# Stores that lag one step more, modulation rows on groups of 32 partitions, and a first stage that also prepares the first attention

## The chip, the cores and the metric

The kernel runs on one core of one Trainium2 chip. A core has TensorE (PE), VectorE (DVE), ScalarE (ACT), GpSimd (POOL) and the DMA queues, of which SyncE (SP) issues most here. The metric is the device time of one execution in microseconds; smaller is better. Before the change it is 1664.45 us, the median of 3 runs (1663.61 to 1664.72).

## What is computed

Two transformer layers on x of shape (2, 512, 512), in float32. Each half of a layer is modulated: from a small vector c come six rows per batch element (shift, scale and gate, twice), the gates kept at least 0.25 from zero.

```python
def _L0_ffn_ref(x, router_w, router_b, router_bias, ew1, eb1, ew2, eb2, ew3, eb3, sw1, ...):   # layer 0, second half
    ...  # softmax over 16 experts, 2 of 4 groups kept, the best 2 experts of each row taken: gate
    def step(y, p):                                    # each expert
        w1, b1, w2, b2, w3, b3, ge = p
        h = jax.nn.silu(xt @ w1 + b1) * (xt @ w2 + b2)
        return (y + ge[:, None] * (h @ w3 + b3), None)
    ...  # plus a shared expert of width 256
...
x = L0_attn_x
mod = (_silu(L0_c) @ L0_wmod).reshape(L0_c.shape[0], 6, 1, -1)
sa, ca, ga, sb, cb, gb = (mod[:, 0], mod[:, 1], mod[:, 2], mod[:, 3], mod[:, 4], mod[:, 5])
ga = (2 * (ga >= 0) - 1) * jnp.maximum(jnp.abs(ga), 0.25)
gb = (2 * (gb >= 0) - 1) * jnp.maximum(jnp.abs(gb), 0.25)
h = _layernorm(x, axis=-1) * (1 + ca) + sa
x = x + ga * _L0_attn_ref(h, ...)      # 32 heads of 128, 8 key heads, rotary, causal softmax
h = _layernorm(x, axis=-1) * (1 + cb) + sb
x = x + gb * _L0_ffn_ref(h, ...)       # experts
mod = (_silu(L1_c) @ L1_wmod)...       # layer 1: the same with its own modulation,
...                                    # attention of 32 heads of 16, and a projection with 8 low-rank experts
```

## The kernel before, in words

The program is a row of stages. Each is a block in which the five engines run their own lists of instructions, written by hand and tied by semaphores. At a stage's end its semaphores are cleared and all engines meet at a barrier (`semaphores`, lines 80 to 93). A product of float32r operands is split: each operand has a high and a low part, and three products are added (`three_passes`, lines 96 to 101). Plain float32 products show in the trace as two records each, called passes here.

**First stage** (`build`, line 1970 on). SP loads c, the first four tiles of x, modulation pieces 0 and 1 (four chunks each, `wmod_first`), the other four tiles of x, then pieces 2 to 5. VectorE takes the layer norm's statistics and normalises tiles of both batch elements (`dve_stats`, lines 260 to 291); PE makes the modulation rows (`pe_rows`, lines 147 to 157: per piece four products of a weight of 2 columns, `silu_c`, with a chunk of 512 columns), turns the first two into columns (`pe_columns`), and transposes the normalised tiles (line 335). ScalarE applies shift and scale (line 319) and writes the high part (line 343), VectorE the low part (line 299). Then PE makes pieces 2 to 5 one after the other, VectorE copies each row out (line 174), makes the gates (lines 191 to 194) and the last columns (lines 184 and 185). SP stores the gates to DRAM and waits for that store.

**First attention** (`layer0_attention`, line 430 on). Weights come in chunks of 128x512 through a ring `a_raw` of four buffers: SP loads a chunk (line 529), ScalarE copies its high part (line 658), GpSimd subtracts for the low part (line 542), which frees the buffer. The first chunks are a key weight, a query weight and two halves of a value weight; PE's first products (line 99 on) need the first. VectorE's rotation (lines 729 and 731) reads a table loaded at the stage's start.

**Slots** (`layer0_experts`, line 967 on). Rows sorted by expert stand in 32 slots of 128 rows. Step s on PE: the products up for slot s+1 (`up_group`: L1129 with the owner rows, an indicator made by GpSimd, then L1132), a transpose of the hidden rows of s (L1141), of the input rows of s+2 (L1119), and the product down for s (L1147). ScalarE: silu of a slot (L1216), the copy of turned inputs (L1207), the copy of y (`take_y`, L1187) into a ring of three, `ys` (the names `e_prod` and `y` in rows are its tiles). GpSimd in step s: the owner rows of slot s, then the store of y for s-2, in one list:

```python
            for s in range(STEPS0):
                if s >= 2:
                    pool.wait_ge(s_["h_mm"], s - 1)
                pool.tensor_copy(owners[:, s % 2, :], ...)
                if s >= 2:
                    store(s - 2)
```

`store` waits for ScalarE's copy of that y. The owner rows of s+1 thus stand behind the store of s-2. SP loads modulation chunks of layer 1 beside the slots' inputs. After the last slot PE makes the six modulation rows of layer 1, GpSimd gathers each token's two result rows by 16 indirect DMAs (L1064), and VectorE copies modulation rows and adds the gathered rows, weighted, into y (L1261), in turns.

**Second attention** has 32 heads of 16 padded to 32. Its product with the values (L1544) works on four heads, each with its own 32 output partitions.

## Time and profile before

| | us |
|---|---|
| median of 3 runs | 1664.45 |
| the profiled execution, whole | 1661.59 |
| its span in the trace | 1659.5 |
| first stage, until attention's first product | 51.43 |
| first attention, until its last addition | about 821 |
| slot loop | 975.7 to 1151.6 |
| modulation, gathers and additions after it | 1151.6 to 1187 |
| PE busy over the span | 1396.4 (84%) |
| DVE, ACT, POOL busy | 884.0, 793.7, 497.7 |

The busy shares are means over stages with different limits. Line numbers L... are those of the kernel before. "Idle" stands in brackets behind an instruction, with the engine, tile and line that ended it. PEclk is the clock that TensorE was granted, 1.00 being 2.4 GHz.

### The profile page before, as it was taken

What the parts mean: (1) busy time and instruction counts of PE and PEld (TensorE: products, weight loads), DVE (VectorE), ACT (ScalarE), POOL (GpSimd) and SP (SyncE); (2) the same over time, 40 slices, a digit from 0 to 9 for tenths busy, and PEclk for the clock granted to TensorE, in tenths of its full rate; (3) what the DMA queues carried; (4) which work ended last, traced back from release to release, by engine and by line L of the source; (5) the groups of instructions that cost most, each with busy time, mean ns of one, the idle gap of its engine ahead of it and who ended that gap; (6) DMA issues with size and microseconds to landing.
All of it is one profiled execution on the core that took longest, in us unless ns stands there. A gap on an engine that the chain in (4) does not pass through costs nothing. (4 is left out here: it accounts for less than half of the span.)

```text
span 1659.5 us, 22497 instructions
## 1 busy us (share of the span) xinstructions
PE 1396.4 (84%) x7532; PEld 1019.4 (61%) x7532; DVE 884.0 (53%) x2383; ACT 793.7 (48%) x1794; POOL 497.7 (30%) x488
## 2 busy tenths in 40 slices
PE   6689999999999989999875997878369677777678
PEld 2578788877887878877755444543158333333567
DVE  6466666766666666666645501011753555553344
ACT  3366766766666675766641222121041455554131
POOL 0552433534244242433200311112445111112340
PEclk9899999999999999999995999899679999998879
DMA  5220100101011010150006634333500000000201
GB/s 203 83 55 16 45 14 7 52 13 47 12 37 34 7 51 1 45 196 21 1 1 224 255 120 142 124 108 106 161 1 1 1 2 1 2 1 26 70 7 45
DMA packets 51955, 97.03 MB, mean 58 GB/s; under 512 B 7261, under 2 KB 15725, under 8 KB 51843
## 3 DMA queue, kind: packets, MB, share of 16 engines
q1 hardware_dynamic: 46003, 78.76, 14.5%
q0 software_dynamic: 5120, 16.78, 2.8%
q8 instruction: 62, 1.02, 0.3%
q14 instruction: 50, 0.41, 0.1%
q10 hardware_dynamic: 720, 0.06, 0.0%
HBM read 72.51 MB, written 23.08 MB: 58 GB/s over the span
## 5 line engine op out<-in xcount | busy, mean ns | idle before, releaser
L549 POOL TENSOR_TENSOR a_turned<-a_by_cos,a_by_sin 128x512 f32<-128x512 f32 x80 | 103.0, 1288 | 406.1 <-DVE a_by_sin L731 406.1
L689 ACT ACTIVATE a_probs<-a_probs,a_negmax 128x128 f32<-128x128 f32 (+3 forms) x256 | 143.1, 559 | 125.0 <-DVE a_negmax L748 123.8
L1643 DVE CUSTOM_DVE_ANT_0 banks<-banks,shade 128x128 f32<-128x128 f32 (+3 forms) x256 | 117.1, 525 | 85.8 <-PE banks L1523 85.8
L748 DVE CUSTOM_DVE_ANT_0 a_probs<-banks,shade 128x128 f32<-128x128 f32 (+3 forms) x256 | 124.4, 486 | 69.8 <-PE banks L101 66.4
L697 ACT ACTIVATE a_probs<-a_probs,a_rsum 128x128 f32<-128x128 f32 (+3 forms) x256 | 140.8, 550 | 0.0
L764 DVE TENSOR_TENSOR a_pt_lo<-banks,a_pt_hi 128x512 fp32r<-128x512 f32 x160 | 105.3, 681 | 33.7 <-ACT a_pt_hi L704 32.9
L1591 ACT ACTIVATE a_probs<-banks 128x512 f32<-128x512 f32 (+1 forms) x192 | 85.5, 533 | 73.7 <-PE banks L1534 73.7
L731 DVE TENSOR_TENSOR a_by_sin<-a_plain,a_table 64x512 f32<-64x512 f32 x160 | 119.2, 745 | 2.2
L99 PE MATMUL banks<-a_wo_hi,a_o_hi 128*128 128x512 f32 x256 | 106.4, 416 | 15.0 <-issue 15.0
L555 POOL TENSOR_TENSOR a_qk_lo<-a_turned,a_qk_hi 128x512 fp32r<-128x512 f32 x80 | 105.4, 1320 | 25.1 <-ACT a_qk_hi L674 25.1
L758 DVE RECIPROCAL a_rsum<-a_rowsum 128x1 f32<-128x1 f32 x256 | 42.0, 164 | 121.3 <-ACT a_probs L689 118.1
L624 PE MATMUL banks<-ident,a_probs 128*128 128x128 f32 x640 | 90.4, 276 | 15.2 <-ACT a_probs L697 15.2
L1677 POOL TENSOR_SCALAR_AFFINE_SELECT a_probs<-a_probs 128x512 f32<-128x512 f32 x64 | 39.8, 634 | 210.3 <-ACT a_probs L1591 210.3
L99 PE MATMUL banks<-h_hi_attention,a_wq_hi 128*128 128x512 f32 x256 | 101.7, 397 | 0.0
L101 PE MATMUL banks<-a_wo_hi,a_o_lo 128*128 128x512 f32 x256 | 100.9, 394 | 0.0
L100 PE MATMUL banks<-a_wo_lo,a_o_hi 128*128 128x512 f32 x256 | 100.6, 393 | 0.0
L100 PE MATMUL banks<-h_lo_attention,a_wq_hi 128*128 128x512 f32 x256 | 100.6, 393 | 0.0
L101 PE MATMUL banks<-h_hi_attention,a_wq_lo 128*128 128x512 f32 x256 | 100.5, 393 | 0.0
L704 ACT ACTIVATE a_pt_hi<-banks 128x512 fp32r<-128x512 f32 x160 | 88.8, 581 | 8.3 <-PE banks L624 8.3
L729 DVE TENSOR_TENSOR a_by_cos<-a_plain,a_table 128x512 f32<-128x512 f32 x80 | 68.0, 850 | 45.6 <-ACT a_plain L665 39.8
L624 PEld LDWEIGHTS banks<-ident,a_probs 128*128 128x128 f32 x640 | 73.6, 141 | 26.0 <-ACT a_probs L697 19.2
L99 PE MATMUL banks<-a_qk_hi 128*128 128x128 f32 (+3 forms) x256 | 80.5, 315 | 4.5 <-POOL a_qk_lo L555 4.5
(315 smaller groups left out, 3407.0 us busy)
## 6 DMA issues: line engine op xcount, KB each, us to landing
a_raw<-in_chunks SPq DMA_DIRECT2D x72, 256.0 KB, 2.6
rows_in<-a_nought SPq DMA_DIRECT2D x64, 128.0 KB, 1.9
w<-in_w SPq DMA_DIRECT2D x16, 512.0 KB, 8.1
xs<-rows_in SPq DMA_DIRECT2D x32, 256.0 KB, 2.6
rows_out<-e_prod POOLq DMA_DIRECT2D x32, 256.0 KB, 2.7
wmod_first<-in_wmod SPq DMA_DIRECT2D x24, 256.0 KB, 7.1
w<-in_w SPq DMA_DIRECT2D x16, 256.0 KB, 9.0
k<-in_l_chunks SPq DMA_DIRECT2D x16, 256.0 KB, 4.7
```

The lines of the kernel that those rows point to most:

```text
L99: pe.matmul(out, lh, rh, start=start, stop=False)
L100: pe.matmul(out, lh, rl, start=False, stop=False)
L101: return pe.matmul(out, ll, rh, start=False, stop=stop)
L549: pool.tensor_tensor(turned[:, n % 2, :], by_cos[:, :], by_sin[:, :], ALU.add).then_inc(s_["roped"], 1)
L555: pool.tensor_tensor(qk[1][:, s % 2, x, :], turned[:, n % 2, :], qk[0][:, s % 2, x, :].bitcast(F32), ALU.subtract).then_inc(s_["qk_done"], 1)
L624: mm = pe.transpose(turn_banks[n % 2][:, h * P:(h + 1) * P], probs[:, unit_of(s, u) % 2, h, j * P:(j + 1) * P], g.ident[:, :])
L689: act.activation(p_, p_, ACT.Exp, scale=-1.0, bias=negmax[:, n % ring:n % ring + 1], accum_out=rowsum[:, n % ring:n % ring + 1]).then_inc( ...
L697: act.activation(p_, p_, ACT.Copy, scale=rsum[:, n % ring:n % ring + 1]).then_inc(s_["normed"], 1)
L731: last = dve.tensor_tensor(by_sin[z:z + half, :], plain[a:a + half, n % 2, :], table[a:a + half, 1, :], ALU.mult)
L748: dve.tensor_tensor_reduce(out=probs[:, unit % 2, h, 0:w], in0=score_banks[n % 3][:, 0:w], in1=g.shade[:, TT * P - w:], scale=-1.0, scalar ...
L764: dve.tensor_tensor(pt[1][:, n % 2, :], turn_banks[n % 2][:, :], pt[0][:, n % 2, :].bitcast(F32), ALU.subtract).then_inc(s_["pt_done"], 1)
L1643: dve.tensor_tensor_reduce(out=unmasked, in0=unmasked, in1=g.shade[:, TT * P - w:], scale=-1.0, scalar=-NEG, op0=ALU.add, op1=ALU.min, acc ...
```

## The change

1. The store of y lags three steps behind the owner rows, not two.
2. In `Modulation`, `silu_c` is widened to 32 columns per chunk (cleared by VectorE first, columns 2 to 31 are zero), and each piece's rows go to a group of 32 PSUM partitions of one bank: pieces 0 and 1 together, then 2 to 5 together. One copy per set takes the rows out; four transposes serve two pieces. The gates are worked on 64 partitions.
3. In the first stage VectorE makes the first modulation columns between the norm's two batch elements, and the low parts of batch 0 inside the second's statistics. ScalarE takes the second root behind its first operation of batch 0.
4. Attention's weight ring, first four chunks, rotary table, and the split of the first two chunks move into the first stage (`FirstWeights`). The gate store is waited for later: by VectorE at attention's start and by SP before it is read. The ring's semaphores and tiles live in the scope around both stages, so one more scope with semaphores ends after attention.
5. After the slots VectorE makes both sets of rows first, then adds.

```diff
     def act(self, act):
         act.wait_ge(self.c_in, 16)
-        act.activation(self.silu_c[:, :, :], self.c[:, :, :], ACT.Silu).then_inc(self.silu, 1)
+        act.wait_ge(self.cleared, 1)
+        act.activation(self.silu_c[:, :, 0:B], self.c[:, :, :], ACT.Silu).then_inc(self.silu, 1)
-    def pe_rows(self, pe, ns):
-        for n in ns:
-            if n == 0:
-                pe.wait_ge(self.silu, 1)
-            pe.wait_ge(self.w_in[n], 16 * KT)
-            if n >= 2:
-                pe.wait_ge(self.row_out, n - 1)
-            for k in range(KT):
-                mm = pe.matmul(self.row_banks[n % 2][0:B, :], self.silu_c[:, k, :], self.pieces[n][:, k, :],
-                               start=(k == 0), stop=(k == KT - 1))
-            mm.then_inc(self.row_mm, 1)
+    def pe_rows(self, pe, which):
+        pe.wait_ge(self.silu, 1)
+        for n in self.SETS[which]:
             pe.wait_ge(self.w_in[n], 16 * KT)
+        for k in range(KT):
+            for at, n in enumerate(self.SETS[which]):
+                mm = pe.matmul(self.row_banks[which][at * self.EACH:(at + 1) * self.EACH, :], self.silu_c[:, k, :],
+                               self.pieces[n][:, k, :], start=(k == 0), stop=(k == KT - 1))
+        mm.then_inc(self.row_mm, 1)
...
     def dve_gates(self, dve, gate):
-        link, raw = self.link, self.row[0:B, 2:4, :]
+        link, raw = self.link, self.row[0:2 * self.EACH, 1, :]
...
+        for n in range(2):
+            own = slice(n * self.EACH, n * self.EACH + B)
+            link(dve.scalar_tensor_tensor(out=gate[0:B, n, :], in0=self.sign[own, :], scalar=-1.0,
+                                          in1=self.row[own, 1, :], op0=ALU.add, op1=ALU.mult))
...
+class FirstWeights:
+    RAW, SPLIT = 4, 2
...
+    def load(self, sync):
+        for c in range(self.RAW):
+            sync.dma_start(self.raw[:, c, :], self.srcs[c]).then_inc(self.raw_in[c], 16)
+        sync.dma_start(self.table[:, :, :], self.rope).then_inc(self.table_in, 16)
+    def high(self, act, c):
+        hi, _, src = self.views(c)
+        act.wait_ge(self.raw_in[c], 16)
+        act.activation(hi, src, ACT.Copy).then_inc(self.raw_hi, 1)
+    def low(self, pool, c):
+        hi, lo, src = self.views(c)
+        pool.wait_ge(self.raw_hi, c + 1)
+        pool.tensor_tensor(lo, src, hi.bitcast(F32), ALU.subtract).then_inc(self.split, 1)
...
 (attention, SP)
-            sync.dma_start(table[:, :, :], rope).then_inc(table_in, 16)
             for c, (_, (what, which, of)) in enumerate(weights):
-                if c >= RAW:
-                    sync.wait_ge(s_["split"], c - RAW + 1)
+                if c < RAW:
+                    continue
+                sync.wait_ge(s_["split"], c - RAW + 1)
...
 (attention, VectorE)
-            dve.wait_ge(table_in, 16)
+            dve.wait_ge(begun.table_in, 16)
+            dve.wait_ge(g.stored, 16)
...
 (slots, GpSimd)
-                if s >= 2:
-                    store(s - 2)
-            store(STEPS0 - 2)
-            store(STEPS0 - 1)
+                if s >= YS:
+                    store(s - YS)
+            for s in range(STEPS0 - YS, STEPS0):
+                store(s)
...
 (after the slots, VectorE)
-            for n in range(6):
-                mod.dve_rows(dve, (n,))
-                if n == 3:
-                    mod.dve_columns(dve, 0)
-                if n >= 2:
-                    add(n - 2)
+            mod.dve_rows(dve, 0)
+            mod.dve_columns(dve, 0)
+            mod.dve_rows(dve, 1)
+            for t in range(2):
+                add(t)
+            mod.dve_gates(dve, g.gate1)
             mod.dve_columns(dve, 1)
-            mod.dve_gates(dve, g.gate1)
-            for t in range(4, NT):
+            for t in range(2, NT):
                 add(t)
...
 (first stage)
-            gate = ph.enter_context(nc.sbuf_tensor("gate_first", [B, 2, D], F32))
+            gate = g.y[0:B, 0:2, :]
...
                 norm.load(sync, range(TT, NT))
+                begun.load(sync)
                 for n in range(2, 6):
...
-                sync.wait_ge(mod.chain, 6)
-                sync.dma_start(a["gate0"], gate[0:B, :, :]).then_inc(stored, 16)
-                sync.wait_ge(stored, 16)
+                sync.wait_ge(mod.chain, 7)
+                sync.dma_start(a["gate0"], gate).then_inc(g.stored, 16)
...
+                pool.wait_ge(norm.normed, NT)
+                for c in range(begun.SPLIT):
+                    begun.low(pool, c)
...
-                norm.act(act, roots_first=True)
+                norm.act(act, root_at=1)
+                for c in range(begun.SPLIT):
+                    begun.high(act, c)
...
-                norm.dve_stats(dve)
-                mod.dve_rows(dve, (0, 1))
-                mod.dve_columns(dve, 0)
-                norm.dve_split(dve)
-                mod.dve_rows(dve, (2, 3))
+                mod.dve_clear(dve)
+                def modulate():
+                    mod.dve_rows(dve, 0)
+                    mod.dve_columns(dve, 0)
+
+                norm.dve_stats(dve, split=True, between=modulate)
+                norm.dve_split(dve, (1,))
+                mod.dve_rows(dve, 1)
                 mod.dve_gates(dve, gate)
-                mod.dve_rows(dve, (4, 5))
                 mod.dve_columns(dve, 1)
```

GpSimd's list in the slots, before: `e_owners` are the owner rows, `rows_out` the stored results, and the first row is the scatter of the inputs.

```order
L1040 DMA rows_in<-h_rows,s_index 4096x512 x16
L1051 COPY e_owners<-s_is_owner 16x128 x3
L1046 DMA rows_out<-e_prod 128x512
L1051 COPY e_owners<-s_is_owner 16x128
L1046 DMA rows_out<-e_prod 128x512
```

And the same place after the change:

```order
L1080 DMA rows_in<-h_rows,s_index 4096x512 x16
L1091 COPY e_owners<-s_is_owner 16x128 x4
L1086 DMA rows_out<-e_prod 128x512
L1091 COPY e_owners<-s_is_owner 16x128
L1086 DMA rows_out<-e_prod 128x512
```

Four owner copies now stand ahead of the first store, and every later one follows a store that is one step older.

VectorE's list in the first stage before, from the second batch element's statistics on (`n_xn` are the normalised tiles, `m_row` the modulation rows, `h_lo_attention` the low parts):

```order
L273 BN_STATS n_stats<-x_first 128x6 x4
L276 BN_AGGR n_mv<-n_stats 128x2 x4
L279 TENSOR_SCALAR n_var<-n_mv 128x4
L283 RECIPROCAL n_rstd<-n_std 128x4
L285 TENSOR_TENSOR n_fix<-n_rstd 128x4
L286 TENSOR_TENSOR n_fix<-n_fix,n_var 128x4
L287 TENSOR_SCALAR n_fix<-n_fix 128x4
L288 TENSOR_TENSOR n_rstd<-n_rstd,n_fix 128x4
L290 TENSOR_SCALAR n_xn<-x_first,n_mv,n_rstd 128x512 x4
L174 COPY m_row<-banks 2x512 x2
L184 COPY mod<-banks 128x16
L185 TENSOR_SCALAR mod<-mod 128x8
```

After the change, from the first modulation rows on:

```order
L176 COPY m_row<-banks 64x512
L185 COPY mod<-banks 128x8
L186 TENSOR_SCALAR mod<-banks 128x8
L277 BN_STATS n_stats<-x_first 128x6 x4
L280 BN_AGGR n_mv<-n_stats 128x2 x4
L283 TENSOR_SCALAR n_var<-n_mv 128x4
L303 TENSOR_TENSOR h_lo_attention<-n_hf,h_hi_attention 128x512 x4
L287 RECIPROCAL n_rstd<-n_std 128x4
```

The modulation moved from behind the second statistics to ahead of them, and four of the eight low parts stand between the variance and the root's reciprocal.

VectorE's list after the last slot, before (`w<-banks` are modulation rows, `y<-w,s_gate,y` the weighted additions):

```order
L174 COPY w<-banks 2x512 x3
L1261 SCALAR_TENSOR_TENSOR y<-w,s_gate,y 128x512 x2
L174 COPY w<-banks 2x512
L184 COPY mod<-banks 128x16
L185 TENSOR_SCALAR mod<-mod 128x8
L1261 SCALAR_TENSOR_TENSOR y<-w,s_gate,y 128x512 x2
```

And after the change:

```order
L176 COPY w<-banks 64x512
L185 COPY mod<-banks 128x8
L186 TENSOR_SCALAR mod<-banks 128x8
L176 COPY w<-banks 128x512
L1302 SCALAR_TENSOR_TENSOR y<-w,s_gate,y 128x512 x4
L191 TENSOR_SCALAR w<-w 64x512
```

The first addition now stands behind both copies of rows, where it stood behind three of six.

## Rows read from the trace of the kernel before

**Rows 1.** Windows by stage: length, busy us (x instructions) per engine, PEclk, DMA.

```profile
975.70:1151.60 175.90, 140.90 (x537) 86.93 (x536) 18.55 (x64) 39.58 (x95) 24.99 (x61) 0.97 0.36 122
1151.60:1187.00 35.40, 22.26 (x66) 5.19 (x65) 19.90 (x30) 0.60 (x1) 18.06 (x17) 0.85 0.49 146
```

**Rows 2.** Waits in 980 to 1150: total us, times, longest.

```profile
POOL rows_out L1046 <- ACT e_prod L1187: 143.3, 29, 8.4
...
PE banks L1129 <- POOL e_owners L1051: 33.1, 29, 1.3
```

**Rows 3.** Timeline of one slot step: start, us, engine, line, op [idle before <-releaser].

```profile
1009.85 0.69 PE L1129 MATMUL banks<-e_own_rows,e_owners 16*128 16x256 f32 x2 [1.13 <-POOL e_owners L1051]
...
1013.05 1.12 PE L1147 MATMUL banks<-w,own_w 128*128 x2
...
1014.43 0.54 POOL L1046 DMA_DIRECT2D rows_out<-e_prod  x1 [4.64 <-ACT e_prod L1187]
1014.97 0.28 POOL L1051 COPY e_owners<-s_is_owner 16x128 f32<-16x128 f32 x1
...
1015.30 0.69 PE L1129 MATMUL banks<-e_own_rows,e_owners 16*128 16x256 f32 x2 [1.13 <-POOL e_owners L1051]
```

**Rows 4.** Timeline of TensorE in the loop's first step.

```profile
978.27 0.69 PE L1129 MATMUL banks<-e_own_rows,e_owners 16*128 16x256 f32 x2
...
982.52 0.69 PE L1129 MATMUL banks<-e_own_rows,e_owners 16*128 16x256 f32 x2
```

**Rows 5.** Windows of two stretches of the slot loop.

```profile
1050.00:1066.00 16.00, 12.53 (x51) 7.62 (x49) 1.75 (x6) 3.77 (x9) 2.44 (x6) 1.00 0.40 138
1066.00:1081.00 15.00, 12.49 (x37) 7.95 (x37) 1.17 (x4) 2.51 (x6) 1.62 (x4) 0.77 0.33 121
```

**Rows 6.** DMA issues in 980 to 1150: count, size, us to landing.

```profile
rows_out<-e_prod POOLq DMA_DIRECT2D x30, 256.0 KB, 2.7
```

**Rows 7.** Timeline after the slot loop.

```profile
1176.83 1.56 POOL L1064 DMA_INDIRECT w<-rows_out,s_index  x1 [0.30 <-issue]
...
1179.55 5.89 DVE L1261 SCALAR_TENSOR_TENSOR y<-w,s_gate,y 128x512 f32<-128x512 f32 x8
...
1186.96 3.75 PE L211 MATMUL banks<-gate,pick 2*128 2x512 f32 x4 [12.70 <-PEq L86]
```

**Rows 8.** DMA issues in 1140 to 1215.

```profile
w<-rows_out,s_index POOLq DMA_INDIRECT x16, 3.7
```

**Rows 9.** Timeline of TensorE in the second attention.

```profile
1366.01 1.06 PE L1544 MATMUL banks<-a_probs,v 128*32 128x512 f32 x8
```

**Rows 10.** Timeline of the first stage and attention's start, by start.

```profile
10.42 9.68 PE L155 MATMUL banks<-wmod_first,m_silu_c 128*2 128x512 f32 x16 [10.42 <-DMA wmod_first<-in_wmod]
13.70 2.73 DVE L273 BATCH_NORM_STATS2 n_stats<-x_first 128x6 f32<-128x512 f32 x4 [2.63 <-DMA x_first<-in_x]
...
18.32 1.92 DVE L290 TENSOR_SCALAR n_xn<-x_first,n_mv,n_rstd 128x512 f32<-128x512 f32 x4
...
22.57 1.45 ACT L319 ACTIVATE n_hf<-banks,mod 128x512 f32<-128x512 f32 x2 [5.29 <-PE banks L335]
...
27.03 13.89 PE L155 MATMUL banks<-wmod_first,m_silu_c 128*2 128x512 f32 x32
...
27.32 1.45 ACT L319 ACTIVATE n_hf<-banks,mod 128x512 f32<-128x512 f32 x2
...
42.35 0.17 DVE L185 TENSOR_SCALAR mod<-mod 128x8 f32<-128x8 f32 x1
44.03 0.35 SPq L523 DMA_DIRECT2D a_table<-in_rope  x1
...
51.43 0.80 PE L99 MATMUL banks<-h_hi_attention,a_wk_hi 128*128 128x512 f32 x1 [9.32 <-POOL a_wk_lo L542]
```

**Rows 11.** Windows around a norm's 16 transposes.

```profile
1206.00:1210.00 4.00, 3.64 (x16) 3.28 (x16) 4.00 (x8) 2.41 (x4) 0.00 (x0) 0.50 0.01 4
1210.00:1214.00 4.00, 0.04 (x1) 0.00 (x0) 3.93 (x11) 2.56 (x5) 0.00 (x0) 0.93 0.00 0
```

More of the change, by code:

```diff
@@ new lines, in pe_columns, with dve_rows @@
+    def pe_columns(self, pe, which):
+        own, wide = self.turned(which), 2 * self.EACH
+        pe.wait_ge(self.row_out, which + 1)
+        for j in range(KT):
+            mm = pe.transpose(self.col_banks[which][:, j * wide:(j + 1) * wide],
+                              self.row[own, which, j * P:(j + 1) * P], self.g.ident[own, own])
+        mm.then_inc(self.cols, 1)
+    def dve_rows(self, dve, which):
+        own = slice(0, len(self.SETS[which]) * self.EACH)
+        dve.wait_ge(self.row_mm, which + 1)
+        dve.tensor_copy(self.row[own, which, :], self.row_banks[which][own, :]).then_inc(self.row_out, 1)
@@ L265, in dve_stats @@
             tiles = range(b * TT, (b + 1) * TT)
+            if b and between is not None:
+                between()
             if self.gate is not None:
@@ L314, in act @@
         for b in range(B):
-            if not roots_first:
+            if b and root_at is None:
                 self.act_root(act, b)
             for k in range(KT):
+                if b == 0 and k == root_at:
+                    self.act_root(act, 1)
                 act.wait_ge(self.turned, b * KT + k + 1)
@@ L469, in layer0_attention @@
         weights = weight_order(first, rest)
+        assert tuple(w for _, w in weights[:RAW]) == begun.ORDER
         MM = ("PROJ", "V", "OUT")
@@ L515, in with_weights @@
         def with_weights(pieces):
-            items = [(at, 1, part, op) for at, part, op in pieces] + [(at, 0, "split", w) for at, w in weights]
+            items = [(at, 1, part, op) for at, part, op in pieces] + [(at, 0, "split", w) for at, w in weights[begun.SPLIT:]]
             return [x[2:] for x in sorted(items, key=lambda x: x[:2])]
@@ L1965, in build @@
         g.ready = ctx.enter_context(nc.semaphore("ready"))
-        g.cleared = ctx.enter_context(nc.semaphore("cleared"))
+        g.cleared, g.stored = (ctx.enter_context(nc.semaphore(n)) for n in ("cleared", "stored"))
         part = ctx.enter_context(ExitStack())
         operands(part, "attention0")
+        g.sem = semaphores(nc, part)
+        begun = FirstWeights(nc, part, g, a["chunks"], a["wv_chunks"], a["rope"])
         with ExitStack() as ph:
```

117 lines of the change are left out of this document (57 added, 60 removed).

## The prediction, made before the changed kernel was run

> **What bounds the kernel now.** I read the view by stretches first, because a share over the whole span mixes stages with different limits. Between 975.70 and 1151.60 TensorE is busy 140.90 of 175.90 us while VectorE, ScalarE and GpSimd are each busy under a quarter of it; between 1151.60 and 1187.00 it is busy 22.26 of 35.40, VectorE 19.90, GpSimd 18.06: there they hand work to each other [rows 1]. In the first of these, the slot loop, something other than load sets the pace. The view of waits names it: TensorE waits 29 times for GpSimd's owner rows, 33.1 us in all and never over 1.3, and GpSimd itself waits 143.3 us for ScalarE's copy of y [rows 2]. GpSimd is idle and yet late: its order is the cause.
>
> The timeline of one step shows how. TensorE starts the owner product (L1129) at 1009.85 and again at 1015.30: 5.45 us a step. In between it starts the last product of the step at 1013.05; ScalarE copies y behind that, GpSimd issues the store at 1014.43, and only then, at 1014.97, makes the owner rows for which TensorE has been idle 1.13 [rows 3]. The loop also contains the same step without that wait. At its start no store stands before owners 2: TensorE goes from 978.27 to 982.52, with the same products in between and no idle: 4.25 us [rows 4].
>
> Twice in the loop the granted clock drops: 1.00 in 1050 to 1066, but 0.77 in 1066 to 1081 [rows 5].
>
> **Part 1, stores lag three steps.** The owner copy of step s+1 now stands behind the store of s-3 instead of s-2. That store's data was written a whole step earlier, so GpSimd is done before TensorE asks. Steps 3 to 31 had the wait: 29 steps, each from 5.45 to 4.25, makes 34.8 us [rows 2, 3, 4]. The bare idle is 33.1; I take the difference of whole steps, since the queued weight load starts earlier too. What is late next? ScalarE's three copies and VectorE's two operations fill under half of a 4.25 step. Four buffers are not needed: the step whose slot is reused was stored three steps before; its store goes out about one step after its copy and lands 2.7 us later [rows 6], while its slot is wanted two steps after that, some 9 us later. GpSimd itself has an issue of 0.54 and a copy of 0.28 per step. No wait is added; the last stores simply follow each other, and the last of them is as late after the last product as before. Bounds: 29 times 1.13, 32.8, if only the idle goes; 39 if a TensorE running free saves another 0.15 per step; on the other side a step of 4.85 (half the gain) if a wait that the single free step does not show takes over.
>
> **Part 2, the clock.** The loop's mean clock is 0.97 over 175.90 us: 0.03 times 175.9 times 2 is 10.6 us at the lower level (1.2 of 2.4 GHz) [rows 1], of them 6.9 between 1066 and 1081 (0.23 times 15.00 times 2) [rows 5]. At half speed 10.6 us do the work of 5.3; I take 5.0. These drops came with TensorE busy 80% of the time (140.90 of 175.90), and after the change it has no idle in a step. I take the 5.0 as gained, with 0 as the other end.
>
> **Part 3, modulation on groups of 32.** Each of the 6 modulation pieces was 4 products with a 2-column weight, two passes each, 0.434 us a pass (13.89 for 32) at the upper clock and about 0.87 at the lower [rows 10]. Now a piece writes its own group of 32 PSUM partitions, 2 pieces together, then 4. Whether such products run side by side is shown by this kernel's second attention: 8 passes of 128*32 weights over 512 columns, in four groups, take 1.06 us, where one after the other they would need 3.5 [rows 9]. So the first set is 8 passes' time (3.5 or, slow, 6.9) instead of 16, the second 8 times 0.5, 4.0 us, instead of 13.9.
>
> After the slot loop this shortens the tail. TensorE: first set from 1151.6 to 1155.1, copy and transposes 1.3, second set to 1160.4, copy to 1161.2. VectorE then has 16 weighted additions at 0.736 (5.89 for 8), the gates and the columns, about 15.2, done by 1176.4 if nothing else were late. But the gathers are: the last is issued at 1176.83 and lands 3.7 later, 1180.5; two additions follow, 1182.0. Before, VectorE ended at 1185.44 [rows 7, 8]. Gain 3.4. The cover of the modulation is these 16 gathers on GpSimd; were it gone, the modulation would be bare for 9.6 us.
>
> **Part 4, the first stage.** Added DMAs in front of the last 16 modulation loads: 4 of 256 KB and one of 512 KB, 1.5 MB; all loads of the stage then end about 4 us later, near 30, and nobody waits: their reader starts at 36.8 (below). They stand behind the x tiles, so no load on the norm's path moves.
> Times in order: the first product now waits for pieces 0 and 1. Piece 1 lands just before the x tiles queued behind it, for which VectorE waits until 13.70 [rows 10]: 13.2 instead of 10.42. Joint passes, slow: 8 times 0.87, to 20.1. Copy, transposes, columns 1.7: 21.8, and ScalarE starts at 22.0, before 22.57. VectorE's second statistics now stand behind this. That batch took 6.54, from 13.70 to 18.32+1.92=20.24: 2.73 for the statistics, 1.92 for the normalised tiles, and 1.89 for the small operations, of which I put 0.6 ahead of ScalarE's root and 1.0 behind it [rows 10]. So: statistics and variance to 25.2; ScalarE, which stands still for the root after its first operation, does 7 more at 0.594 (27.32-22.57 for 8), to 29.5; VectorE splits until 30.2, then normalises to 33.1. TensorE's 16 transposes take 3.6 at the lower clock, to 36.8 [rows 11]; ScalarE's second batch takes 4.75 from 34.0, to 38.8, and the two weight pieces of attention on ScalarE and GpSimd follow inside the stage. TensorE's second set: 36.8 to 40.8. From the end of the products to the end of the stage it was 1.6 (40.92 to 42.52); the five gate operations now also stand there, at about 0.6 each by the 0.48 of a 128x512 operation in the row at 18.32: 3.0. The stage ends at 45.4 instead of 42.52: **2.9 us later**.
> But attention then starts at once. Before, its first product came at 51.43 after 9.32 idle: loads issued from 44.03, landing, two splits. Now its weights are split and only the 1.51 from 42.52 to 44.03 remains: first product at 47.0. Gain 4.5. The chunks for the next heads are issued at the stage's start as soon as splits free the ring, and are read about 9 us after it, the distance they had. The gate store's landing is now waited for by VectorE at attention's start, in front of its first rotation, which needs the whole first projection anyway.
> The transposes of batch 1 begin on a cold engine here. In the norm after the slots, 16 of them ran at 0.50 in 1206 to 1210 and the clock was 0.93 in 1210 to 1214 [rows 11]: transposes were all the engine did before it rose, so I let the second set run at the upper level. The Trainium skill, page "TensorE: Matmul & The Clock Gate", Part 4 (PE-mode transpose), says the opposite: the full clock does not engage for transposes, since they do not count as busy in the same way. By that rule the second set would run at the lower level; the trace disagrees, so it is a rival only.
> One more scope with semaphores ends after attention. With one scope the change of stage took 1.51 [rows 10], with two 1.52 (1185.44 to 1186.96) [rows 7]: between 0 and 1.5, I take 0.5.
> Uncertain here: the start of the second set, by 3 us either way.
>
> **The sum.** 34.8 + 5.0 + 3.4 + 4.5 - 0.5 = 47.2. The profiled execution took 1661.59 (span 1659.5): 1614.4. It lay 2.9 below the median 1664.45, from which I subtract instead: **1617.3 us**.
>
> **Rivals.**
> (a) The clock drops stay, because they have another cause than the idle: 1622.3. For: they come in one stretch of the loop only, while the idle is everywhere. Against: the lower level follows idle elsewhere (0.50 in 1206 to 1210, after a pause).
> (b) The first stage gives nothing back: VectorE's longer order (statistics, splits, normalising in one row) moves the stage's end by 7 instead of 3: 1621.8. For: the chain is engines handing over to each other in turn. Against: each link is from a row.
> (c) Column groups run one after the other: start 8.3 worse than before, tail 4.8 worse: 34.8+5.0-8.3-4.8-0.5 = 26.2, 1638.3. Rows 9 speak against it; for it, only that those products read one moving tensor and these read different ones.
> (d) A new wait in the slot loop: the free step is one step, at the loop's start, when ScalarE had no y to copy. If the steady step is 4.85, 17.4 is lost: 1634.7.
> (e) Slower: the three-deep ring of y. ScalarE's copy for step s needs the store of s-3 landed, and the store is now issued later relative to it. The loop closes over three steps: step = (landing + 0.9)/3. It decides from a landing of 11.9 us, and outweighs the other gains (7.4 without the clock) from 5.71 a step, a landing of 16.2; at 18 the step is 6.3 and the time 1682. For: each step's DMA, three transfers of 256 KB, is now packed into 4.25. Against: the landing is 2.7 [rows 6].
> (f) The clock does not rise behind transposes: 8 joint passes at double time, 4.0 later: 1621.3.
>
> **How the numbers follow.** Forecast 0.48, (a) 0.17, (b) 0.12, (c) 0.05, (d) 0.11, (e) 0.03, (f) 0.04. Below, the free step may save 0.15 more (4.4) and the start 3: 1610. Above, (a), (b) and (f), and two of them together (1626.8), with some of the first bound: 1630. Outside stay (c), (d), (e): 0.19. A measurement tells 0.2%, 3.3 us, from no change; only (e) is not faster, and some 0.01 in between: faster 0.96, same 0.01, slower 0.03.
>
> **What would show it.** The owner product's wait for GpSimd gone from the view of waits and 4.25 between its starts; clock 1.00 throughout the loop; the two sets as joint records of about 1 us per 8 passes; attention's first product near 47 with no wait for a split; VectorE's last addition near 30.4 after the loop's end, just behind the last gather's landing. Wrong would be: a step over 4.4 (another wait), records of the second set in a row for 14 us, a stage end beyond 48.

## The result, and the profile after

The changed kernel takes 1618.09 us, the median of 4 runs (1615.8 to 1619.84), against 1664.59 of the kernel before in the same rounds: a ratio of 0.9715 (95% interval 0.9694 to 0.9736). 1617.3 was predicted. The profiled execution took 1615.8, its span 1614.10 against 1659.54: 45.44 less. Cut at points that both traces have, this is where they went (all in us):

| stretch | before | after | gained |
|---|---|---|---|
| to attention's first product | 51.43 | 45.01 | 6.42 |
| to attention's last addition | 820.71 | 823.78 | -3.07 |
| to the first issue of the next stage | 1.58 | 1.97 | -0.39 |
| norm and router, to the first owner product | 102.00 | 101.49 | 0.51 |
| slot loop, to the first modulation product | 175.92 | 135.95 | 39.97 |
| to the first issue of the next stage | 35.27 | 32.62 | 2.65 |
| the rest | 472.63 | 473.28 | -0.65 |

Line numbers are those of the kernel that a row is from. The slot loop and what follows it, by stretches (columns: stretch, length, then busy us and instructions of PE, its weight loads, DVE, ACT, POOL, then PEclk, DMA share, GB/s):

```profile
972.20:1108.20 136.00, 134.06 (x538) 83.43 (x536) 18.59 (x64) 39.61 (x95) 25.06 (x61) 1.00 0.46 158
1108.20:1140.80 32.60, 8.12 (x57) 2.43 (x56) 16.85 (x27) 0.60 (x1) 17.02 (x17) 0.68 0.53 157
```

TensorE is busy for 134.06 of 136.00 at a clock of 1.00, where it was for 140.90 of 175.90 at 0.97 [rows 1]. The waits of that stretch (total, times, longest):

```profile
POOL rows_out L1086 <- ACT e_prod L1227: 101.9, 29, 5.9
ACT gate L1247 <- PE banks L1159: 90.1, 30, 3.5
```

TensorE's 29 waits for the owner rows [rows 2] are gone from the view, and GpSimd waits 101.9 for ScalarE instead of 143.3. TensorE's timeline of one step in the middle of the loop:

```profile
1004.54 0.69 PE L1169 MATMUL banks<-e_own_rows,e_owners 16*128 16x256 f32 x2
...
1007.74 1.12 PE L1187 MATMUL banks<-w,own_w 128*128 x2
1008.79 0.69 PE L1169 MATMUL banks<-e_own_rows,e_owners 16*128 16x256 f32 x2
```

4.25 from owner product to owner product, with nothing in brackets: what the one free step of before showed [rows 4]. The first stage (start, length, engine, line, tiles, and in brackets the idle before it and what ended that):

```profile
12.54 6.02 PE L157 MATMUL banks<-wmod_first,m_silu_c 128*32 128x512 f32 x16 [12.54 <-DMA wmod_first<-in_wmod]
...
18.60 0.68 DVE L176 COPY m_row<-banks 64x512 f32<-64x512 f32 x1 [7.09 <-PE banks L157]
...
20.23 2.47 DVE L277 BATCH_NORM_STATS2 n_stats<-x_first 128x6 f32<-128x512 f32 x4
20.48 0.78 ACT L324 ACTIVATE n_hf<-banks,mod 128x512 f32<-128x512 f32 x1 [11.93 <-PE banks L340]
...
29.36 1.91 DVE L294 TENSOR_SCALAR n_xn<-x_first,n_mv,n_rstd 128x512 f32<-128x512 f32 x4
31.33 3.47 PE L340 MATMUL banks<-ident,n_xn 128*128 128x128 f32 x16 [9.64 <-DVE n_xn L294]
...
34.73 3.64 PE L157 MATMUL banks<-wmod_first,m_silu_c 128*32 128x512 f32 x32
...
38.20 1.27 POOL L470 TENSOR_TENSOR a_wk_lo<-a_raw,a_wk_hi 128x512 fp32r<-128x512 f32 x1 [35.49 <-ACT a_wk_hi L465]
...
39.78 1.63 DVE L192 SCALAR_TENSOR_TENSOR m_row<-m_row 64x512 f32<-64x512 f32 x1
...
43.53 0.17 DVE L186 TENSOR_SCALAR mod<-banks 128x8 f32<-128x8 f32 x1
...
45.01 0.77 PE L99 MATMUL banks<-h_hi_attention,a_wk_hi 128*128 128x512 f32 x1 [5.36 <-PEq L86]
```

The 32 passes of the second set take 3.64 from start to end, where one behind the other they took 13.89 [rows 10]. The window around them (columns as above):

```profile
32.00:36.00 4.00, 4.00 (x27) 2.98 (x29) 0.84 (x2) 3.44 (x6) 0.00 (x0) 0.69 0.00 0
```

A mean clock of 0.69 over 4.00 is 2.5 us at the lower level, so the level rose at about 34.5 (an estimate from this row), while TensorE was still at the 16 transposes that started at 31.33 and ended at 34.80. Attention's first product comes 1.31 after the stage's end at 43.70, and what it waited for is its own queue, not a split. GpSimd's split from 38.20 on runs beside VectorE's gates: one operation of 64x512 takes 1.63 there. And the end of the stage after the slots:

```profile
1133.12 0.94 POOL L1104 DMA_INDIRECT w<-rows_out,s_index  x1 [0.30 <-issue]
...
1136.71 1.54 DVE L1302 SCALAR_TENSOR_TENSOR y<-w,s_gate,y 128x512 f32<-128x512 f32 x2 [1.12 <-DMA w<-rows_out,s_index]
1140.82 0.33 SPq L1378 DMA_DIRECT2D p_trig<-in_rope  x1
```

The last addition ends at 1138.25, 30.05 behind the loop's end at 1108.20. The next stage begins only 2.57 later; before, that was 1.5 [rows 7].

### The profile page after: what moved, and what is told of

It is laid out like the page before. It is cut to its first block and busy times, and to the rows that moved or that the text cites. A ratio compares the mean times of both kernels' runs of the same rounds, so it can differ in the third digit from the quotient of the medians.

```text
span 1614.1 us, 22470 instructions
## 1 busy us (share of the span) xinstructions
PE 1362.4 (84%) x7516; PEld 1011.6 (63%) x7516; DVE 878.1 (54%) x2379; ACT 793.8 (49%) x1794; POOL 497.0 (31%) x488
## 5 line engine op out<-in xcount | busy, mean ns | idle before, releaser
L803 DVE TENSOR_TENSOR a_pt_lo<-banks,a_pt_hi 128x512 fp32r<-128x512 f32 x160 | 105.3, 682 | 35.3 <-ACT a_pt_hi L743 34.9
L768 DVE TENSOR_TENSOR a_by_cos<-a_plain,a_table 128x512 f32<-128x512 f32 x80 | 67.6, 845 | 36.8 <-ACT a_plain L704 31.1
```

What stands on the lines that cost most here:

```text
L803: dve.tensor_tensor(pt[1][:, n % 2, :], turn_banks[n % 2][:, :], pt[0][:, n % 2, :].bitcast(F32), ALU.subtract).then_inc(s_["pt_done"], 1)
```

## The experiments

**The lag alone.** The kernel before, with one part of the change:

```diff
-                if s >= 2:
-                    store(s - 2)
-            store(STEPS0 - 2)
-            store(STEPS0 - 1)
+                if s >= YS:
+                    store(s - YS)
+            for s in range(STEPS0 - YS, STEPS0):
+                store(s)
```

> The kernel before with one edit: the store of y lags three steps. Theory (the prediction's): 29 steps go from 5.45 to 4.25 (34.8) and the low-clock stretches of the loop go with TensorE's idle (about 5): 39.8 less than before, about 1624.8, the loop from first to last owner product as short as in the changed kernel. Rival (clock has another cause, and the later start of the loop moved it out of the way in the changed kernel): 34.8 less, about 1629.8, with a granted clock under 1.00 somewhere in the loop. Second rival (the other parts feed the loop, by queues or memory): over 1632.

Measured: 1624.93 (1619.01 to 1627.68), ratio 0.9752 (0.9722 to 0.9782). The loop's stretch is that of the changed kernel, at 1.00:

```profile
974.60:1110.60 136.00, 134.05 (x538) 83.48 (x538) 18.59 (x64) 39.56 (x95) 25.07 (x61) 1.00 0.47 158
```

All of the loop's gain is this one edit; the other parts feed nothing into it. In all 11 traces with a lag of three steps the loop is 135.9 to 136.0 long, at a clock of 1.00.

**The lag back.** The same four lines the other way round, in the changed kernel:

```diff
-                if s >= YS:
-                    store(s - YS)
+                if s >= 2:
+                    store(s - 2)
```

> The changed kernel with the lag set back to two steps. Theory: the wait for the owner rows is back 29 times (34.8) and the low-clock stretches too (about 5): 1618.1 + 40 = 1658. Rival (clock drops had another cause): 1653 and a clock of 1.00 in the loop. The other parts alone are then worth 6 to 7 against the kernel before (1664.6).

Measured: 1658.65 (1652.69 to 1664.78), ratio 0.9966 (0.9947 to 0.9984), 40.6 more than the changed kernel. The wait is back, and so is the lower clock. The other parts alone are worth 5.5 against the kernel before (2.7 to 8.8), where 6 to 7 was expected. The wait, and the loop's window:

```profile
PE banks L1169 <- POOL e_owners L1091: 33.0, 29, 1.3
```

```profile
970.20:1147.80 177.60, 142.65 (x539) 88.12 (x538) 18.59 (x64) 39.57 (x95) 24.99 (x61) 0.96 0.36 121
```

**Is it the idle that brings the clock down?** The kernel before, with products thrown away in TensorE's idle time:

```diff
                 bank = g.bank[2 + s % 2][:, 0:2 * INTER]
-                pe.wait_ge(s_["owners_set"], s + 1)
                 if s >= 2:
                     pe.wait_ge(s_["h_done"], s - 1)
+                if s >= 3:
+                    for _ in range(2):
+                        pe.matmul(bank, g.ident[:, :], w12[:, 0, 0, :], start=True, stop=True)
+                pe.wait_ge(s_["owners_set"], s + 1)
```

> The kernel before, where TensorE, ahead of its wait for the owner rows, makes two more products of 128*128 over 256 columns into the same bank (about 1.0 us, thrown away by the next product's start), in the 1.13 us in which it stood idle. The steps stay at 5.45. Theory (the idle brings the clock down): the clock is 1.00 throughout the loop and the time about 5 less, 1659.5. Rival (another cause): the stretches at the lower level stay and the time is that of before, 1664.6, or more by what the filler delays (0 to 0.3 a step, up to 9).

Measured: 1656.06 (1654.68 to 1663.36), ratio 0.9954 (0.9936 to 0.9971). The filler (L1130) lies in the idle, and the owner products still come 5.45 apart:

```profile
1010.33 1.03 PE L1130 MATMUL banks<-w,ident 128*128 128x256 f32 x4
1011.63 0.69 PE L1132 MATMUL banks<-e_own_rows,e_owners 16*128 16x256 f32 x2 [0.27 <-POOL e_owners L1051]
...
1015.78 1.03 PE L1130 MATMUL banks<-w,ident 128*128 128x256 f32 x4
1017.08 0.69 PE L1132 MATMUL banks<-e_own_rows,e_owners 16*128 16x256 f32 x2 [0.27 <-POOL e_owners L1051]
```

```profile
977.50:1148.30 170.80, 161.03 (x653) 105.29 (x652) 18.59 (x64) 39.57 (x95) 24.99 (x61) 1.00 0.37 126
```

The clock is 1.00 and the loop 170.8 long against 175.9 at 0.97: 5.1 less, with more work and the same steps of 5.45. Rival (a) is out: the lower level came only where TensorE had the idle (0.97 in the kernel before, 0.96 with the lag back) and in none of the 12 traces with a lag of three steps or with the idle filled. The idle alone doesn't say when: it stands in every step, and the kernel before fell to the lower level only in 1043 to 1050 and in 1066 to 1081. Why there stays open. The whole time fell by 8.1, by the interval 4.8 to 10.7; what is over 5.1 lies outside the loop, where the code is that of before, and is put down to scatter (below); 5.1 lies inside the interval.

**Do the groups have to alternate?** The changed kernel with each piece's four products in a row:

```diff
-        for k in range(KT):
-            for at, n in enumerate(self.SETS[which]):
+        for at, n in enumerate(self.SETS[which]):
+            for k in range(KT):
```

> The changed kernel, where the modulation products of a set go out piece by piece (four of one piece, then four of the next) instead of in turns between the groups of 32 partitions. Theory (products run side by side only when neighbours in the list write different groups): the second set takes 32 * 0.434 = 13.9 instead of 3.64, the first at the lower clock up to twice as long (+4 to +6); after the slots VectorE's 14 last additions stand behind 21 us of products and end about 6 later. Sum 18 to 23: about 1638. Rival (TensorE overlaps them in any order, by its own look-ahead): under 3 more, 1618 to 1621.

Measured: 1629.3 (1627.74 to 1631.09), ratio 0.9783 (0.9763 to 0.9802), 11.2 more than the changed kernel: less than the theory's 18 to 23, more than the rival's 3.

```profile
12.74 7.64 PE L157 MATMUL banks<-wmod_first,m_silu_c 128*32 128x512 f32 x16 [12.74 <-DMA wmod_first<-in_wmod]
...
36.76 9.42 PE L157 MATMUL banks<-wmod_first,m_silu_c 128*32 128x512 f32 x32
...
51.67 0.76 PE L99 MATMUL banks<-h_hi_attention,a_wk_hi 128*128 128x512 f32 x1 [4.25 <-PEq L86]
```

The second set takes 9.42, between 3.64 (in turns) and 13.89 (without groups). After the slots, where the pieces lie in tiles with different names, the change from one piece (`h`) to the next (`own_w`) can be seen:

```profile
1125.17 0.62 PE L157 MATMUL banks<-own_w,m_silu_c 128*32 128x512 f32 x1
1125.59 0.59 PE L157 MATMUL banks<-h,m_silu_c 128*32 128x512 f32 x1
1125.62 0.59 PE L157 MATMUL banks<-own_w,m_silu_c 128*32 128x512 f32 x1
1126.02 0.59 PE L157 MATMUL banks<-h,m_silu_c 128*32 128x512 f32 x1
```

All passes of `h` stand ahead of those of `own_w` in the list, and yet the first of `own_w` starts ahead of the last three of `h`, beside them. Neither theory had it: by these starts TensorE takes up the next group's products while the last few of this group still wait. 3 changes of group save 13.89-9.42 = 4.5, so about three and a half passes of 0.434 each (an estimate). (The Trainium skill, page "TensorE: Matmul & The Clock Gate", Part 3 (Packing small matmuls), says that matmuls keep their order in start and end; the rows disagree for the starts. Ends of products are modelled in a trace and decide nothing.) Of the 11.2, 6.66 are the later start of attention (51.67 against 45.01) and 3.9 the stage after the slots (36.52 against 32.62).

**The first stage, taken apart.** Three edits of the changed kernel. First, the order of before for the norm, weights still early:

```diff
-                norm.dve_stats(dve, split=True, between=modulate)
-                norm.dve_split(dve, (1,))
+                norm.dve_stats(dve)
+                modulate()
+                norm.dve_split(dve)
```

> The changed kernel with the norm's order of before in the first stage: VectorE takes both batch elements' statistics first, then makes the first modulation columns, then splits; ScalarE takes both roots first. Weights still early. Theory (the new order is not what gains, it costs): statistics run in the 8 us in which VectorE now waits for the first set (until 18.60), the second batch's transposes need not wait for them, the second set starts when its loads have landed, at about 29 instead of 34.73, and the stage ends about 3.9 earlier: attention's first product near 41 instead of 45.0, 1614. Rival (the order as it is now gains, since ScalarE starts sooner): attention's first product later than 45.0, 1619 or more.

Measured: 1611.56 (1610.75 to 1613.34), ratio 0.9662 (0.9624 to 0.9701).

```profile
12.84 5.58 PE L157 MATMUL banks<-wmod_first,m_silu_c 128*32 128x512 f32 x16 [12.84 <-DMA wmod_first<-in_wmod]
13.42 2.72 DVE L277 BATCH_NORM_STATS2 n_stats<-x_first 128x6 f32<-128x512 f32 x4 [1.52 <-DMA x_first<-in_x]
...
30.33 5.38 PE L157 MATMUL banks<-wmod_first,m_silu_c 128*32 128x512 f32 x32 [4.05 <-DMA wmod_first<-in_wmod]
...
39.75 0.17 DVE L186 TENSOR_SCALAR mod<-banks 128x8 f32<-128x8 f32 x1
...
41.23 0.76 PE L99 MATMUL banks<-h_hi_attention,a_wk_hi 128*128 128x512 f32 x1 [4.24 <-PEq L86]
```

The statistics start at 13.42 instead of 20.23, inside the time in which VectorE otherwise waits, and attention's first product comes 3.78 sooner. At that point the new order costs 3.8. The second set now waits for its loads (4.05 us, until 30.33), which hides part of what the order of before would give.

Second, the two splits left to attention:

```diff
-    RAW, SPLIT = 4, 2
+    RAW, SPLIT = 4, 0
```

> The changed kernel without the two splits in the first stage; chunks and table are still loaded there. Theory: GpSimd's two subtractions no longer slow VectorE's gate operation beside them (1.63 against 0.69), so the stage ends about 1.2 earlier, and attention's first product waits for one split (0.6 + 1.3 + handing over, 2.2): about 1 later in all, 46, 1619. Rival (the early splits are the gain): 3 or more later.

Measured: 1619.41 (1617.48 to 1624.56), ratio 0.9719 (0.9676 to 0.9761); attention's first product at 46.24, 1.23 later. The splits gain little at that point, since VectorE's gates beside them get slower: GpSimd's two run from 38.20 to 40.87 in the changed kernel, and the operation that starts at 39.78 there ends at 41.41, 0.54 after them; alone it takes 0.68. (The Trainium skill, page "SBUF — State Buffer", section "Who interferes with whom", says that a VectorE instruction with two SBUF inputs contends with a GpSimd instruction that reads SBUF; the 1.63 beside the split, against 0.68, agrees.)

Third, loads and splits left to attention:

```diff
-    RAW, SPLIT = 4, 2
+    RAW, SPLIT = 4, 0
 (first stage, SyncE)
-                begun.load(sync)
 (attention, SyncE, ahead of its own chunks)
+            begun.load(sync)
```

> The changed kernel with neither loads nor splits in the first stage: attention begins with the table, the first four chunks and their splits, as before. Theory: the stage ends 1.2 earlier (no splits beside the gates), and attention's first product comes 7.4 after the first issue, as before (44.03 to 51.43): near 51, 6 later than now, 1624. Rival (the 1.5 MB of early loads hold up the second modulation set): the stage ends 4 or more earlier and the loss is 3 or less.

Measured: 1618.51 (1615.87 to 1620.67), ratio 0.9705 (0.9664 to 0.9745). Attention's first product came at 49.80, 4.79 later than in the changed kernel (about 6 was expected), but the time did not follow: 0.4 more instead of 6. Because of that both ran once more, in the same rounds:

> The changed kernel once more, beside the next one, to tell how far its own executions lie apart. Theory (TensorE's clock near attention's end and behind it differs between executions of one code, by some 3 us): median within 2 of 1618.1, and in this profile the stretch from the 78th projection's copy (784.93) to attention's last addition (868.79), 83.86 long, may come out at 81. Rival (that stretch belongs to this code): 83.8 again.

> The kernel without early loads and splits once more, in the same rounds as the changed kernel. Its trace showed attention's first product 4.79 later than the changed kernel's, and its time was only 0.4 higher. Theory (the difference was hidden by the scatter of the clock): 3 to 5 more than the changed kernel in the same rounds. Rival (a later attention falls better against the clock and gives the loss back for good): within 1 of it.

Measured: the changed kernel 1615.69 (1612.0 to 1618.98), ratio 0.9712 (0.9689 to 0.9734); the one without early loads 1617.94 (1615.08 to 1624.11), 0.9728 (0.9703 to 0.9753). 2.25 apart, with intervals that overlap: neither 4.8 nor 0 is excluded, neither the theory (3 to 5) nor the rival (within 1) is met, and what early loading is worth in the whole time stays open. The changed kernel's median lay 2.4 from 1618.1, a little outside the 2 expected.

By the slot loop the traces no longer show the 4.8. The loop's first owner product starts at 972.64 and 971.86 in the two traces without early loads; in the four traces of the code that has them (the changed kernel twice, the one with the lag back, the one without the last additions) it starts at 972.25, 972.19, 970.20 and 972.13. So at the loop's start nothing of the 4.8 is left against three of the four, and about 2 against the fourth.

Why it is hard to see is in the records of attention's last 80 us, which no edit touches. They stand here for before, after, the filler's kernel and the changed kernel's second profile:

```profile
791.25:872.15 80.90, 66.30 (x319) 53.06 (x319) 42.58 (x113) 44.43 (x104) 8.43 (x7) 0.96 0.00 1
```

```profile
784.93:868.80 83.87, 69.26 (x319) 55.42 (x319) 42.59 (x113) 44.54 (x105) 8.44 (x7) 0.92 0.00 1
```

```profile
791.83:875.60 83.77, 69.17 (x319) 55.26 (x319) 42.56 (x113) 44.55 (x105) 8.44 (x7) 0.92 0.00 1
```

```profile
786.34:868.66 82.32, 67.71 (x319) 54.07 (x319) 42.55 (x113) 44.43 (x105) 8.44 (x7) 0.94 0.00 1
```

The same 319 products take 80.90 at a clock of 0.96, 83.87 at 0.92, 83.77 at 0.92 and 82.32 at 0.94. The third has exactly the code of the first up to there, the fourth that of the second. So one code shows different lengths, by up to 3 us, and the difference between before and after need not come from the change. Whether the changed kernel meets the longer form more often no run here settles: from attention's first product to its last addition, its code took 823.6 to 824.1 in all four traces, the code of before 820.7, 820.6 and 823.4.

**Gates into attention.** VectorE's five gate operations and the gate store, moved from the first stage's end to attention's start (the rows kept in `g.y`, which attention writes only later):

```diff
 (attention, VectorE)
+            mod.dve_gates(dve, gate, begun.gated)
             dve.wait_ge(begun.table_in, 16)
-            dve.wait_ge(g.stored, 16)
 (attention, SyncE, behind the fourth chunk)
+                if c == RAW + 3:
+                    sync.wait_ge(begun.gated, 5)
+                    sync.dma_start(gate_out, gate).then_inc(g.stored, 16)
```

> The changed kernel with VectorE's five gate operations and the gate store moved from the first stage's end to attention's start, where VectorE waits for its first rotation. Theory (the gates alone set the stage's end): the stage ends with GpSimd's second split, 40.9 instead of 43.70; attention's first product near 42.3 instead of 45.0, 1615.4. VectorE is free again 4.3 after attention's start and its first rotation comes 5.9 after it. Rival (the gates delay the rotation, or SyncE's wait for them delays the next chunks): the gain is lost again before the second head, 1618.

Measured: 1610.9 (1607.79 to 1613.75), ratio 0.9652 (0.9613 to 0.9691).

```profile
30.92 3.68 PE L343 MATMUL banks<-ident,n_xn 128*128 128x128 f32 x16 [9.64 <-DVE n_xn L297]
...
34.53 4.72 PE L157 MATMUL banks<-wmod_first,m_silu_c 128*32 128x512 f32 x32
...
42.10 0.47 PE L99 MATMUL banks<-h_hi_attention,a_wk_hi 128*128 128x512 f32 x1 [1.57 <-PEq L86]
```

Attention's first product comes at 42.10, as expected, 2.91 sooner. The first rotation stands 6.5 behind it, where it was 5.9; the changed kernel's own traces have 5.9 to 7.1. At the slot loop's first owner product 1.1 of the 2.91 is left (971.10 against 972.25), less than the 2 by which one code differs there. The median fell by 7.2, which is more than the trace accounts for; what is over goes to the scatter, and so what the gates' move alone is worth stays open.

**Both, and the loads behind the modulation pieces.** The edits of the two kernels that gained (the norm's order of before, the gates in attention), and:

```diff
-                begun.load(sync)
                 for n in range(2, 6):
                     for k in range(KT):
                         mod.load(sync, n, k)
+                begun.load(sync)
```

> Three edits of the changed kernel together: the norm's order of before in the first stage; the gates and their store at attention's start; attention's first weights loaded behind the last modulation pieces. Theory (each link of the first stage is what the traces of the two single edits showed): the second set starts near 27, as its pieces land 4 earlier, the stage ends with GpSimd's second split at 34.5 and attention's first product comes near 36.5 instead of 45.0: 8.5 less than the changed kernel, 1609.5. Rival (the two gains of 6.5 and 7.2 by the medians add up): 1604.5. Rival (VectorE's gates delay the first rotation now that attention starts sooner): over 1612.

Measured: 1606.57 (1602.27 to 1611.14), ratio 0.9646 (0.9623 to 0.9668) beside 0.9712 (0.9689 to 0.9734) of the changed kernel in the same rounds: faster than both kernels, 9.1 by the medians.

```profile
26.21 3.64 PE L157 MATMUL banks<-wmod_first,m_silu_c 128*32 128x512 f32 x32
...
33.05 1.26 POOL L474 TENSOR_TENSOR a_wq_lo<-a_raw,a_wq_hi 128x512 fp32r<-128x512 f32 x1
33.32 0.17 DVE L186 TENSOR_SCALAR mod<-banks 128x8 f32<-128x8 f32 x1
...
35.30 0.77 PE L99 MATMUL banks<-h_hi_attention,a_wk_hi 128*128 128x512 f32 x1 [2.22 <-PEq L86]
```

The second set starts at 26.21, GpSimd's second split at 34.31 ends the stage, and attention begins at 35.30: 9.71 sooner. The slots' first owner product starts at 963.48, 8.8 sooner, so here the gain lasts. By the trace it is 1.2 better than the theory, by the median 3. The first rival, the sum of the two medians' gains (1604.5), lies inside the interval of the measured ratio and is not excluded; by the trace, 3.78 and 2.91 make 6.7, and the other 3.0 are put down to the loads' new place, since the second set no longer waits for its pieces; no run moved the loads alone. The second rival's delay does not show: the first rotation (41.56) stands 6.3 behind the first product.

**Who ends the stage after the slots?** The changed kernel without the last two of the 16 additions (it leaves tile 7's share out of y):

```diff
-            for t in range(2, NT):
+            for t in range(2, NT - 1):
                 add(t)
```

> The changed kernel without the last two weighted additions (tile 7's rows are gathered but not added). Theory (GpSimd's own end, 5.3 after its last gather, sets the end of this stage, not VectorE): the next stage starts as late after the last gather's issue as now, 7.70 (1133.12 to 1140.82). Rival (VectorE's last addition sets it): 1.5 to 2.6 sooner.

```profile
1132.96 0.95 POOL L1104 DMA_INDIRECT w<-rows_out,s_index  x1 [0.30 <-issue]
1134.03 1.54 DVE L1302 SCALAR_TENSOR_TENSOR y<-w,s_gate,y 128x512 f32<-128x512 f32 x2 [1.40 <-DMA w<-rows_out,s_index]
1140.74 0.33 SPq L1378 DMA_DIRECT2D p_trig<-in_rope  x1
```

VectorE now ends at 1135.57, and the next stage still begins 7.78 behind the last gather's issue, 7.70 without the edit. So VectorE's last addition does not set it. TensorE, ScalarE and SyncE have no record between 1118 and 1140, so by exclusion it is GpSimd, whose last record is that gather. Whether its end follows from the gather's issue or from its landing no run here separates. In the traces with the grouped rows it was 7.70 to 7.92; in those with the rows of before, where VectorE was later, 10.1. This kernel ran once, in 1615.92.

## Why the prediction was right, step by step

- **Stores lag three steps**, 34.8 predicted. Right: the loop gained 39.97, of which 5.1 are the clock's (the kernel with the filler) and 34.9 the steps'. The free step of [rows 4] was the steady step; rival (d) with 4.85 and rival (e) are out, since the stores land 2.7 after their issue as before and no ScalarE wait for the ring appears.
- **The clock**, 5.0 predicted. Right, and shown from three sides: 1.00 with the lag alone, 0.96 with the lag back, 1.00 with the idle filled while the steps stay at 5.45. The loop at 0.97 holds some 10 us at 1.2 GHz instead of 2.4, which is worth 5.1. Rival (a)'s argument that the drops come in one stretch only leaves one out: the kernel before has two (1043 to 1050 and 1066 to 1081).
- **The stage after the slots**, 3.4 predicted, 2.65 measured. The additions were right (30.05 behind the loop's end, 30.4 predicted). The failed step is "VectorE's last addition ends the stage": GpSimd is not through until some 6.2 after its last gather's issue (an estimate: 7.70, less the 1.5 of the change of stage), and this took over from VectorE. That GpSimd could be the later one was not in the sum. 2.57 lay between the last addition and the next stage, 1.1 more than before.
- **The first stage**, 4.5 predicted, 6.42 measured. The joint passes ran as assumed, but each point on the way came earlier than predicted (in brackets): the first product at 12.54 (13.2), the first set 6.02 (7), ScalarE at 20.48 (22.0), the second set at 34.73 (36.8), the stage's end 43.70 (45.4), the change of stage 1.31 (1.51). One link was longer than predicted and was not in the sum: GpSimd's split beside VectorE's gates makes an operation of 0.68 (in the kernel with the norm first) into 1.63. That the stage would end later (2.9 predicted, 1.18 measured) was seen; that the new order alone moved attention's first product by 3.8 was not. And the 6.42 hold only at that product: at the slot loop's first owner product the two profiles lie 3.47 apart (975.72 and 972.25), with 2 to 3 between executions of one code.
- **The extra scope**, 0.5 taken, 0.39 measured.
- **The range.** The sum was 47.2 and the span fell by 45.44. The terms themselves came to 48.65 (39.97, 2.65, 6.42, less 0.39); 3.07 went in attention, 0.65 in the last stages, and 0.51 came back between them, for which there was no term. All three are stretches whose code is all but unchanged and whose length differs between executions of one code. The medians lie 46.5 apart, 0.8 from the prediction. That closeness is luck in part: the terms came out 1.45 above their sum, and stretches without a term took 3.2 back.
- **Rival (c)** is out by the changed kernel and half true in the kernel with one piece at a time. **Rival (b)** is out: attention's first product came 6.42 sooner, and at the slots' first owner product 3.47 of it was still there.
- **Rival (f)**, the Trainium skill's rule, page "TensorE: Matmul & The Clock Gate", Part 4 (PE-mode transpose), that the full clock does not engage for transposes: in the trace the second set started at 34.73 right behind 16 transposes and took 3.64, the full clock's time, and the level rose at about 34.5, before the transposes had ended. The changed kernel's trace disagrees with the rule. In the kernel with the gates in attention the set behind the same transposes took 4.72, its first 2 us at the lower level: there the granted clock was 0.50 until 36.5. That trace alone fits the rule too. The price that rival (f) put on it, 4.0, was 0 in one and 1.1 in the other.

## What to carry to other kernels

When a stretch shows an idle engine in every step and one step without it, the free step is a good forecast of all, as it was here (34.8 predicted, 34.9 measured). TensorE's lower clock in that stretch should be counted as part of the idle's price: filling the idle gave it back even with the wait in place. Work is well placed where its engine waits anyway: the statistics in VectorE's wait for the first set brought attention's first product 3.8 sooner, the gates out of the stage's last link 2.9. Such a gain should be followed to the next meeting point of the engines before it is counted, since the 4.8 of the early loads were gone there. Products for different groups of 32 output partitions should be issued in turns.

## What the hardware showed that was not expected

- Four groups issued in turns run nearly four times as fast (32 passes in 3.64); issued group by group they still overlap in part (9.42), and after the slots a few products of the next group start ahead of the last of this one.
- After the last indirect gather's issue, 7.70 to 7.92 pass until the next stage begins, also when VectorE is done 5.17 before that. By exclusion GpSimd holds the stage open, for some 6.2 us (an estimate), though the gathers of that stage land 3.6 after their issue.
- A subtraction of GpSimd beside VectorE's operation on 64x512 made that 1.63 instead of 0.68, and the five gate operations at attention's start took 6.1 beside GpSimd's splits, 3.0 in a stage without them.
- One and the same code differs by up to 3 us over 80, with the granted clock (0.92 to 0.96), and the last stages, whose code no edit touches, took from 472.2 to 478.8 over the profiles here. Gains of a few us in this kernel don't show in medians of four or five; points in the trace show them, and show also where they are lost again.
